# Cross-attention and ternary FFN on one core: input, norm and weight-load work re-placed around the batch boundary

### Which function is being tuned?

```python
# x, ctx: (4, 512, 512); img = ctx[:, :257], txt = ctx[:, 257:]
xn = layernorm(x)
q  = rms_norm(xn @ q_w + q_b, nq_s)                  # norm over all 2048 columns
kt = rms_norm(txt @ k_w + k_b, nkt_s);  vt = txt @ v_w + v_b
ki = rms_norm(img @ ki_w + ki_b, nki_s); vi = img @ vi_w + vi_b
o  = sdpa(q, kt, vt) + sdpa(q, ki, vi)               # two softmaxes per head
x  = x + o @ o_w + o_b
y  = layernorm(x)
x  = x + bitlinear(silu(bitlinear(y, w1)) * bitlinear(y, w3), w2)   # 8-bit x, ternary w
```

### What does the change do?

The bias addition to the residual comes after the head's k tiles on GpSimd (for batches 1 to 3), and SyncE loads the residual after two key weight loads. The q norm sum comes four k tiles later, and the k norm sum comes behind the first early v job of the core. ScalarE issues the core's weight loads, at later slots. The next batch's x goes to the room of the first keys at unit 36 of the core; its statistics, root and normalisation come in slots 66 to 71, and its transposes and halves between the output tiles of the drain, in banks 0 to 2.

```diff
+        c_rows = [vt_raw[:, 0:2048].rearrange("p (t n) -> p t n", t=NT),
+                  vt_raw[:, 6144:8192].rearrange("p (t n) -> p t n", t=NT)]
+        x_kt = head_unit(kt, 0).rearrange("p a (t n) -> p a t n", t=2)
+        def x_tile(b, t):
+            return x_kt[:, t // 2, t % 2, :] if b else c_rows[1][:, t, :]
...
+        c_bank = [bank[5], bank[6], bank[7], bank[4]]
+        def x_bank(b, k):
+            return bank[k % 3] if b else c_bank[k]
+        STATS_SLOT, ROOT_SLOT, XN_SLOT = 66, 69, 71
...
 # SyncE, head(b)
                 sp.dma_start(x_mid[b - 1], xres[:, :, :]).then_inc(s_mid, 16)
-                sp.wait_ge(s_lnm, 8 * b)
-                sp.wait_ge(s_mid, 16 * b)
-                sp.dma_start(xres[:, :, :], x_view[b]).then_inc(s_xres, 16)
                 sp.wait_ge(s_qk, 32 * b + 4)
                 load(WK, 0)
                 sp.wait_ge(s_qk, 32 * b + 8)
                 load(WKI, 0)
-                if b < NB - 1:
-                    sp.wait_ge(s_itr, 8 * b + 8)
-                    sp.wait_ge(s_cmx, b + 1)
-                    load_x_raw(b + 1)
+                sp.wait_ge(s_lnm, 8 * b)
+                sp.wait_ge(s_mid, 16 * b)
+                sp.dma_start(xres[:, :, :], x_view[b]).then_inc(s_xres, 16)
 # SyncE, core(b): the loads at u = 0, 3, 11, 27, 44, 60 go, and
+                    if u == 36 and b < NB - 1:
+                        sp.wait_ge(s_smm, NU * b + 16)
+                        load_x_raw(b + 1)
 # GpSimd, head(b)
-                if b:
-                    add_bias(b)
                 for j in range(H):
                     qk_high(b, 0, j)
...
                 if b == 0:
                     pool.wait_ge(s_ast, 16)
                     statistics(16, 20, RADD)
+                else:
+                    add_bias(b)
 # ScalarE, head(b), k tiles
-                    if j == 3:
+                    if j == 7:
                         act.wait_ge(s_ssr, 2 * b + 1)
                         act.activation(rq[:, 1, :], rq[:, 0, :], ACT.Sqrt).then_inc(s_sqn, 1)
-                    if j == 6 and b < NB - 1:
-                        layernorm_root(b + 1)
-                    if j == 12 and b < NB - 1:
-                        x_high(b + 1)
 # ScalarE, core(b)
+            def load(w, c):
+                j, _ = PLACE[w, c]
+                act.dma_start(ws[:, j], w_split[w, c].rearrange("p a (k n) -> p a k n", k=NK)).then_inc(s_wl[j], 16)
+            def weights(b, s):
+                if s == 3:
...
+                    act.wait_ge(s_v, 16 * b + 4)
+                    load(WV, 2)
+                    load(WVI, 2)
+                if s == 10:
+                    act.wait_ge(s_v, 16 * b + 8)
+                    load(WV, 3)
+                    load(WVI, 3)
+                if s == 17:
+                    act.wait_ge(s_v, 16 * b + 12)
+                    load(WO, 0)
+                    load(WO, 1)
+                if s == 33:
+                    act.wait_ge(s_v, 16 * b + 16)
+                    load(WO, 2)
+                    load(WO, 3)
+                if s == 50 and b < NB - 1:
+                    act.wait_ge(s_op, 16 * b + 4)
+                    load(WQ, 0)
+                if s == 66 and b < NB - 1:
+                    act.wait_ge(s_op, 16 * b + 8)
+                    load(WQ, 1)
...
                         e.then_inc(s_exp, 1)
+                    weights(b, s)
...
+                    if b < NB - 1 and s == ROOT_SLOT:
+                        layernorm_root(b + 1)
...
+                if b < NB - 1:
+                    x_high(b + 1)
 # VectorE, head(b), k tiles
-                    if j == 2:
+                    if j == 6:
                         q_norm_sum(b)
-                    if j == 4 and b < NB - 1:
-                        layernorm_statistics(b + 1)
-                    if j == 5:
+                    if j == 9:
                         q_norm(b)
-                    if j == 8 and b < NB - 1:
-                        layernorm(b + 1)
-                    if j == 13 and b < NB - 1:
-                        x_low(b + 1)
 # VectorE, core(b)
+                    if b < NB - 1 and s == STATS_SLOT:
+                        layernorm_statistics(b + 1)
+                        dve.wait_ge(s_rlo, 4 * b + 4)
+                        step(dve.memset(acc_q[:, :], 0.0))
+                    if b < NB - 1 and s == XN_SLOT:
+                        layernorm(b + 1)
...
-                if b < NB - 1:
-                    dve.wait_ge(s_rlo, 4 * b + 4)
-                    step(dve.memset(acc_q[:, :], 0.0))
                 for i in range(NT):
                     job_read(b, ("o", NC - 1, i))
+                    if b < NB - 1 and i == 1:
+                        x_low(b + 1, (0, 1, 2))
+                    if b < NB - 1 and i == 2:
+                        x_low(b + 1, (3,))
 # TensorE, head(b), k tiles
-                    if j == 1:
+                    if j == 5:
                         pe.wait_ge(s_acc, 32 * b + 16)
...
-                    if j == 10 and b < NB - 1:
-                        pe.wait_ge(s_ssr, 2 * b + 1)
-                        transpose_x(b + 1)
+            def k_norm_sum(b):
                 pe.wait_ge(s_acc, 32 * b + 32)
-                if b < NB - 1:
-                    pe.wait_ge(s_ilo, 8 * b + 12)
-                else:
-                    pe.wait_ge(s_ssr, 2 * b + 1)
+                pe.wait_ge(s_ssr, 2 * b + 1)
                 pe.matmul(bank[4], ones[:, :], acc_k[:, :], start=True, stop=True).then_inc(s_ssq, 1)
 # TensorE, core(b)
                 for job in JOBS[1][:EARLY_JOBS]:
                     half_job(b, job, 0)
                     half_job(b, job, 1)
+                    if job[2] == 0:
+                        k_norm_sum(b)
...
                 for i in range(NT):
                     half_job(b, ("o", NC - 1, i), 0)
                     half_job(b, ("o", NC - 1, i), 1)
+                    if b < NB - 1 and i == 1:
+                        wait(pe, s_raw, NU * (b + 1))
+                        transpose_x(b + 1, (0, 1, 2))
+                    if b < NB - 1 and i == 2:
+                        transpose_x(b + 1, (3,))
```

More of the change, by code:

```diff
@@ L159, in head_unit, with x_loaded @@
             return buf_[:, :, c * HC:(c + 1) * HC, :].bitcast(F32).rearrange("p a h s -> p a (h s)")
-        x_raw = vt_raw[:, 6144:8192].rearrange("p (t n) -> p t n", t=NT)
-        c_raw0 = vt_raw[:, 0:2048].rearrange("p (t n) -> p t n", t=NT)
+        c_rows = [vt_raw[:, 0:2048].rearrange("p (t n) -> p t n", t=NT),
+                  vt_raw[:, 6144:8192].rearrange("p (t n) -> p t n", t=NT)]
         def c_raw(b):
-            return x_raw if b else c_raw0
+            return c_rows[min(b, 1)]
+        x_kt = head_unit(kt, 0).rearrange("p a (t n) -> p a t n", t=2)
+        def x_tile(b, t):
+            return x_kt[:, t // 2, t % 2, :] if b else c_rows[1][:, t, :]
+        def x_loaded(b):
+            return 16 + 32 * b
         f_raw = vt_raw[:, 0:NK * F]
@@ L200, in build @@
         bank = [psum[:, i, :] for i in range(8)]
-        x_bank = [bank[5], bank[6], bank[7], bank[4]]
+        c_bank = [bank[5], bank[6], bank[7], bank[4]]
+        def x_bank(b, k):
+            return bank[k % 3] if b else c_bank[k]
         s_const = sem("constants_made")
@@ L485, in load_x_raw @@
             def load_x_raw(b):
-                sp.dma_start(x_raw, x_view[b]).then_inc(s_xin, 16)
+                if b == 0:
+                    sp.dma_start(c_rows[1], x_view[0]).then_inc(s_xin, 16)
+                else:
+                    for a in range(2):
+                        sp.dma_start(x_kt[:, a], x_view[b][:, 2 * a:2 * a + 2, :]).then_inc(s_xin, 16)
             def load_context_raw(b):
@@ L538, in first_head @@
                 load_raw(WV, 2)
-                load_x_raw(1)
                 store_split(5)
@@ L568, in first_head @@
                 sp.dma_start(xres[:, :, :], x_view[0]).then_inc(s_xres, 16)
-                for t in range(6):
+                for t in (4, 5):
                     sp.wait_ge(s_wst[t], 16 * [e[2] for e in SPLITS].count(t))
@@ L644, in core @@
                     if u == 0:
-                        sp.wait_ge(s_v, 16 * b + 4)
-                        load(WV, 2)
-                        load(WVI, 2)
                         row(b, 0)
@@ L873, in x_high @@
                     act.wait_ge(s_itr, b * 8 + k + 1)
-                    act.activation(xt[:, 0, k, :], x_bank[k], ACT.Identity, scale=SX).then_inc(s_ihi, 1)
+                    act.activation(xt[:, 0, k, :], x_bank(b, k), ACT.Identity, scale=SX).then_inc(s_ihi, 1)
             def context_high(b):
@@ L880, in context_high @@
                     act.wait_ge(s_itr, b * 8 + 4 + k + 1)
-                    act.activation(ct[:, 0, k, :], x_bank[k], ACT.Identity, scale=sc[:, 0:1]).then_inc(s_ihi, 1)
+                    act.activation(ct[:, 0, k, :], c_bank[k], ACT.Identity, scale=sc[:, 0:1]).then_inc(s_ihi, 1)
             def layernorm_root(b):
@@ L973, in head @@
```

(32 more changed lines are left out.)

### What did one profiled run look like?

One profiled execution on the slowest core, in us unless ns is written; L12 is line 12 of the kernel. 1 busy time (PEld: TensorE's weight loads), 2 busy tenths in 40 slices (PEclk: granted clock), 3 DMA queues, 4 the chain that ended last, 5 costly groups with the idle time before them and its releaser, 6 DMA issues.

```text
span 1512.7 us, 22481 instructions
## 1 busy us (share of the span) xinstructions
PE 1254.2 (83%) x6431; PEld 631.2 (42%) x6447; DVE 1131.0 (75%) x2997; ACT 907.5 (60%) x2048; POOL 498.6 (33%) x1002
## 2 busy tenths in 40 slices
PE   2866449999987888899887899999788988978886
PEld 1344313434444743333346533344366433434443
DVE  4888666899537578997276689892576889958886
ACT  4468755777245556775274567761654777727775
POOL 0221102545332224453132144540321444524542
PEclk9978769999998999999988999999789999998999
DMA  9366666777663638787816477788254777761001
GB/s 354 120 223 253 227 253 167 169 168 146 158 206 83 229 142 206 169 149 135 268 57 216 167 189 168 143 153 234 82 162 170 188 164 168 132 241 43 28 28 42
DMA packets 343376, 249.60 MB, mean 165 GB/s; under 512 B 290625, under 2 KB 307649, under 8 KB 328162
## 3 DMA queue, kind: packets, MB, share of 16 engines
q1 hardware_dynamic: 343000, 248.22, 59.1%
q10 hardware_dynamic: 266, 0.08, 0.0%
HBM read 138.91 MB, written 36.86 MB: 116 GB/s over the span
## 4 chain that ended last, share of the span: by engine, by line
DVE 27%; PE 16%; issue 15%; DMA 12%; ACT 9%; POOL 5%; SPq 1%; DVEq 0%; POOLq 0%; ACTq 0%
DMA pt<-wide 8%; DVE wide L1553 5%; PE psum L1710 5%; PE psum L1712 5%; PE psum L1711 5%; ACT buf L1019 4%; DVE buf L1537 3%; POOL snmax L779 3%; DMA x_mid<-xres 2%; DVE acc_q L1356 2%; DVE qt L1654 2%; DVE qt L1625 1%; PE psum L1923 1%; DVE qt L1652 1%; DMA xres<-in_x_dram 1%
## 5 line engine op out<-in xcount | busy, mean ns | idle before, releaser
L1019 ACT ACTIVATE buf<-buf,snmax 128x257 f32<-128x257 f32 (+1 forms) x512 | 254.6, 499 | 102.6 <-POOL snmax L779 102.5
L1710 PE MATMUL psum<-xc,ws 128*128 128x255 f16 (+2 forms) x768 | 251.5, 327 | 67.3 <-ACT buf L896 43.7
L1711 PE MATMUL psum<-xc,ws 128*128 128x255 f16 (+2 forms) x768 | 250.6, 326 | 0.0
L1712 PE MATMUL psum<-xc,ws 128*128 128x255 f16 (+2 forms) x768 | 250.1, 326 | 0.0
L1537 DVE CUSTOM_DVE_ANT_0 buf<-psum,rob,rq 128x257 f32<-128x257 f32 (+1 forms) x512 | 225.0, 477 | 1.8 <-PE psum L1712 1.8
L1553 DVE SCALAR_TENSOR_TENSOR wide<-buf,srp,wide 128x257 f16<-128x257 f32 (+1 forms) x512 | 222.6, 478 | 0.0
L789 POOL TENSOR_SCALAR wide<-buf,srec 128x255 f16<-128x255 f32 x256 | 138.3, 540 | 102.7 <-DMA pt<-wide 81.7
L779 POOL TENSOR_SCALAR snmax<-smax 128x2 f32<-128x2 f32 x256 | 83.9, 328 | 265.8 <-DVE smax L1537 263.7
L1028 ACT ACTIVATE wide<-buf,srp 128x257 f16<-128x257 f32 x256 | 128.0, 500 | 55.6 <-DMA pt<-wide 55.5
L1710 PEld LDWEIGHTS psum<-xc,ws 128*128 128x128 f16 x768 | 79.3, 103 | 115.2 <-issue 80.6
L1353 DVE TENSOR_TENSOR qt<-buf,qt 128x512 f16<-128x512 f32 x64 | 48.3, 755 | 95.3 <-POOL qt L732 95.1
(11 more groups left out here) (265 smaller groups left out, 2714.8 us busy)
## 6 DMA issues: line engine op xcount, KB each, us to landing
ws<-w_split SPq DMA_DIRECT2D x80, 1024.0 KB, 6.2
w_split<-ws SPq DMA_DIRECT2D x16, 1024.0 KB, 5.0
w_split<-pt SPq DMA_DIRECT2D x8, 1024.0 KB, 10.4
vt<-in_L_ffn_w_dram SPq DMA_DIRECT2D x8, 704.0 KB, 9.6
ffn_t<-vt SPq DMA_DIRECT2D x3, 1408.0 KB, 7.0
vt<-in_x_dram SPq DMA_DIRECT2D x4, 1024.0 KB, 5.4
qt<-in_L_xattn_q_w_dram SPq DMA_DIRECT2D x8, 512.0 KB, 9.7
vt<-in_ctx_dram SPq DMA_DIRECT2D x4, 1024.0 KB, 5.9
```

What stands on the lines that cost most here:

```text
L1019: e = act.activation(buf[:, n % 8, c0:c1], buf[:, n % 8, c0:c1], ACT.Exp, bias=snmax[:, n % 8, k:k + 1], accum_out=ssum[:, n % 8, k:k + 1])
L1710: pe.matmul(dst, lh, rh, start=first, stop=False)
L1711: pe.matmul(dst, lh, rl, start=False, stop=False)
L1712: return pe.matmul(dst, ll, rh, start=False, stop=last)
```

### What were the times without the change?

| what | value |
|---|---|
| time, median of 3 | 1516.28 us (1513.57 to 1521.03) |
| profiled execution, time / span | 1514.56 us / 1512.7 us |
| mean granted TensorE clock | 0.935 |
| PE busy | 1254.2 us (83%) |
| DVE busy | 1131.0 us (75%) |
| ACT busy | 907.5 us (60%) |
| POOL busy | 498.6 us (33%) |
| chain that ended last | DVE 27%, PE 16%, issue 15%, DMA 12%, ACT 9%, POOL 5% |

### What happened to the run time?

Run time went up by 0.52%.

The changed kernel takes 1521.47 us (median of 20 runs, 1512.66 to 1530.72), the kernel before 1514.4 us in the same series: a ratio of 1.0052, 95% interval 1.0036 to 1.0069. It is slower by half a per cent. The profiled execution took 1528.79 us, its span is 1526.9 us.

What follows compares the result with a forecast made beforehand. It took GpSimd's q tiles, held at batch boundaries by the residual's store, load and bias on the chain that ended last, as what the change frees: 36 + 3 = 39 us, 1516 - 39 = 1477 us, range 1450 to 1503.

Steps and rivals of the forecast that it cites:

- The residual off the q tiles' path: At three batch boundaries, GpSimd's q halves no longer wait for residual store, load and bias: 12 us each, 36 us in all.
- The next x made ready in the drain: 16 transposes leave the k phase for the equally full drain: no change but for waits around them, 3 us in all.
- The core's loads on a second queue: In the core, weight loads no longer stand ahead of transposes, but same bytes, same engines, issues partly hidden: counted as even.
- The rival that the forecast named: In the core, second-queue loads delay transposes: 81.7 us grown by half, 12 us issue unhidden, 1530 us; chance of slower 0.06.

### Why was the prediction wrong?

The kernel was forecast at 1477 us and took 1521.47 us: 7 us slower than before instead of 39 us faster. The main cause: the weight loads of the core, put on ScalarE's queue, cost about 40 us, which the forecast had counted as even. With these loads back on SyncE, and all else changed, the kernel takes 1482.84 us; the kernel before with nothing but these loads moved takes 1556.24 us, 41.9 us more than its 1514.3 us. TensorE pays in its score matmuls: their wait for VectorE's row maxima, behind the late transposes, is 66.1 us in the changed kernel and 25.5 us with the loads back on SyncE.

- **The residual off the q tiles' path: right in the mechanism, the size in part by luck.** Forecast 12 us at each of three boundaries, 36 us. With the bias addition and the residual's load moved alone, the stretches between the cores shrink by 34.9 us, 11.6 us each, and the kernel takes 1486.03 us, 28.3 us less. It was sized by TensorE's later idle time, 13.3 us in two stretches of the q phase of batch 2, and not by the 21.6 us of store, load and addition. But 6.7 of the 13.3 us were TensorE's wait for the q squares, which stays when the residual alone moves (20.9 us in three batches, 20.2 us before); and some 2.7 us of the residual's waits lay ahead of the stretches. The two waits for banks of q tiles in that phase are 5.50 and 3.76 us, 9.3 us, and over the kernel such waits fall by 28.6 us: 9.5 us a boundary, about the time won.
- **The next x made ready in the drain: mis-sized.** Forecast 3 us, because the transposes only change place. Alone it gives 12.3 us. The term left out TensorE's waits ahead of these transposes: 28.1 us in four, of which 8.7 us at the kernel's start stay and 13.75 us are in the first batch's k phase. The row stood in the trace of before.
- **The norm sums later: left out of the sum.** Alone they cost 11.6 us. TensorE no longer waits 6.7 us for the q squares, but then stands still 11.4 us at the fifth k tile for a key chunk that SyncE loads behind a transpose. With that load issued first, and the core loads in halves on SyncE, the kernel with later sums takes 1443.78 us and the one with early sums 1447.06 us (1439.64 to 1450.14), so the loss is gone.
- **The core's loads on a second queue: the step that failed.** The forecast said that the loads would no longer stand ahead of the transposes, that the same bytes still go through the same engines, and counted these as even. They do not come out even. GpSimd's wait for transposes rose from 81.7 to 137.7 us, and the four cores by 55.5 us in the profiled executions. It is the bytes and not ScalarE's part in them: with 38 loads of 4 KB on ScalarE and the real ones on SyncE the kernel takes 1484.68 us, the same as without them, and with the bytes halved on ScalarE (the low halves of the weights left out) it takes 1485.57 us, in a single run. The first two pairs of loads are also issued some 8 to 10 us later in the core than before, and the later ones later still; loads on SyncE at those places were not tried.

By themselves the four parts measure -28.3, -12.3, +11.6 and +41.9 us, a sum of +12.9 us; together they measure +7.1 us. The rival that the forecast named, the transposes' wait grown by half and 12 us of issues unhidden, was the right mechanism: the wait grew by 69% (56.0 of 81.7 us), while the issues cost nothing that can be seen. A slower kernel was given a chance of 0.06: the forecast took the loads ahead on the shared queue and the shared engines to balance, and named no row for that balance.

How the mechanism reads in the traces: on one queue two loads of 1024 KB run first at 404 GB/s, and then the transposes' packets, 2395 in 3 us. On two queues both are under way at once, and a stretch of 4 us carries 53 GB/s, with 306 transpose packets beside 18 large ones; once the loads are through, the transposes' packets are 1149 in 1 us. The Trainium skill, "DMA: Bandwidth & Descriptors", section "Queues, rings and completion order", says that a DMA engine takes turns between queues packet by packet. Packets of both queues in one stretch agree with that. The Trainium skill, same page, section "Issuing engines are not separate DMA queues", says that issuing on several engines only saves issue time. The trace agrees that no bandwidth is won, and goes further: here the move cost 41.9 us. Why the mixed stretch falls that far below either kind alone is not settled, nor why loads issued by GpSimd (1507.83 us, with 22 us of issues on GpSimd itself) cost less than on ScalarE's queue.

### What carries over to other kernels?

Here a bulk load on the queue of latency-bound transposes finished quickly and let them go on; on a second queue it delayed them longer. So move a load to another engine's queue only after measuring it alone. Cut it instead: two parts of 512 KB, one a unit on the same queue (and the next x in four parts), took the kernel from 1482.84 to 1458.1 us, while parts of 256 KB came too late for TensorE (1479.61 us). A wait that is taken away is a gain only if the next operand is there: look at what the engine would need next (here a key chunk behind another transfer) before the sum is counted. And ask of each idle stretch what ended it: about half of the idle time that sized the residual's term belonged to another wait.

### What did the runs show of the hardware that was not expected?

In the stall for transposes after the loads at 875.6 us, TensorE's next matmul waited for them as well, 5.69 us until 892.40 us, and its clock fell. Windows of the changed kernel, in the order of the table of the head above (PE, PEld, DVE, ACT, POOL, granted clock, DMA share, GB/s):

```profile
886.00:888.00 2.00, 0.71 (x4) 0.10 (x2) 0.00 (x0) 0.00 (x0) 0.00 (x0) 1.00 1.38 49
888.00:890.00 2.00, 0.00 (x0) 0.00 (x0) 0.00 (x0) 0.00 (x0) 0.00 (x0) 1.00 1.46 80
890.00:892.00 2.00, 0.00 (x0) 0.00 (x0) 0.00 (x0) 0.51 (x1) 0.59 (x2) 0.64 1.06 175
892.00:894.00 2.00, 1.60 (x4) 0.59 (x5) 0.73 (x3) 1.85 (x6) 1.40 (x6) 0.50 0.87 181
```

The granted clock is 1.00 up to 890 us, 0.64 from 890 to 892 us, and 0.50 from 892 to 894 us, the lower of the two levels (1.2 of 2.4 GHz), when TensorE works again. The DMA share is 1.38 and 1.46 in the two stretches in which the rate is 49 and 80 GB/s: packets are under way all the time, but little is moved. The fastest kernel of the study, core loads in halves on SyncE and the key chunk first, takes 1443.78 us, 4.7% less than the kernel before.
